# A hybrid attention kernel on eight cores: the exponentials of the first two steps of the long stage right behind their logarithms, the query projection by flagged weights, the last statistics block by block

## The chip, the cores and the metric

One Trainium2 chip, eight cores, one program on all of them. Two batches of 1024 tokens are computed; four cores share a batch, and each of them writes one quarter (256 tokens) of the output. There is no exchange between the cores: each computes the earlier stages for all 1024 tokens of its batch. The metric is the device time of the slowest core in microseconds (us).

## The reference, cut to what matters

Four residual blocks, each on a layer-normalised x of width 128:

```
x = x + attn_a(layernorm(x))   # 16 heads of 64, band of 16 tokens to each side, softmax
x = x + ffn(layernorm(x))      # sigmoid gate, squared relu, token shift
x = x + attn_b(layernorm(x))   # 16 heads of 8, no softmax (below)
x = x + ffn(layernorm(x))
```

and in attn_b, for each head:

```
q = elu(x @ Wq + bq) + 1 ; k = elu(x @ Wk + bk) + 1 ; v = x @ Wv + bv
num[i,j] = rope(q)[i] . rope(k)[j]      den[i,j] = q[i] . k[j]
out = sum_j (num / den)[i,j] * v[j]     then  out @ w_out + b_out
```

Every pair of tokens needs one reciprocal of den for each of the 16 heads.

## The kernel before, in words

The kernel is written engine by engine. Each engine runs its instructions in the order written, and semaphores (`wait_ge`, `then_inc`) order them against each other. The order is set by hand; there is no planner.

**Units.** From the second block on the tokens go in three units: unit 0 has blocks 0 to 3 of 128 tokens, unit 1 blocks 4 and 5, unit 2 blocks 6 and 7. `x3` holds the normalised input of attn_b with tokens along the free axis. ScalarE writes it unit by unit in `turned_mid(u)` (L1120), which counts `b_tev`. `norm_mid(u)` on VectorE (helper line L1392) precedes it, and TensorE's transposes `turn_mid(u)` (L770) stand between.

**Queries.** A core needs queries only for its own 257 columns. VectorE's `select_queries(quarter)` (L1470, L1473) sums the four quarters of x3, each times a flag `mine` (1 for the core's own quarter, 0 otherwise), into `x3q`. Three quarters are done after unit 1 and the last one after unit 2. Then TensorE's `project_queries` (L794) makes two products, q with the weights as they are (bank 0) and q with swapped columns for the rotary turn (bank 1). VectorE takes bank 0 twice (L1547, below and above zero), ScalarE applies the exponential (`exp_query(0)`, L1198), VectorE adds the parts (L1550) and masks them to the first quad (L1552, `mq_first`). Bank 1 goes through ScalarE's Identity (L1202, `qp_swap`), GpSimd's `turn_queries` (L518, L519), ScalarE's `exp_query(1)` (also L1198) and back to GpSimd (L522 to L527), which leaves the rotated queries in `q_rot`.

**The way of the rotated queries.** SyncE stores `q_rot` to DRAM in four DMAs (L411) and loads it back, spread over partitions, in eight (L415) as `rqx`. GpSimd's `gather(0)` and `gather(1)` (L535) wait for all eight. Behind them in GpSimd's queue stand `select_rows` (L503 to L513) and `features(2, ...)` (L481). Those features are the weights of the third quad's products.

**The long stage.** 32 steps, four quads of eight blocks. Step s has `den(s)` on TensorE (L921): eight recorded matmuls, three of the four rows of heads into banks 4 to 6, the fourth into bank 7 or 0. ScalarE inverts the three by `log(s)` (L1207) and `inverse(s)` (L1212, exp of minus the log). VectorE inverts the fourth by `divide(s)` (L1557, reciprocal). `z(s)` on TensorE (L960) multiplies these by the features and adds into banks 1 and 2. `den(s)` waits for `log(s-1)` and for `divide(s-2)`. `z(s)` waits for `inverse(s)`, `divide(s)`, and for the features of its quad: z(16) for `features(2, ...)`. In the steady part TensorE runs den(s+2), z(s), den(s+3), z(s+1) and so on.

**Fillers.** `stay_warm` (L592) issues bf16 matmuls of 512 columns on zeros into a bank nobody reads. Their numbers stand in `WARM_TAIL`, `WARM_DEN` and `WARM_END`.

**The end.** `last_outputs` (L941) adds the last two pairs of heads into the three blocks of `x4` (banks 3, 4 and 5). VectorE takes statistics (L1572, L1576), ScalarE the inverse root (L1238, L1240), VectorE normalises (L1581), TensorE transposes (L993), and the last feed-forward block follows. Between L941 and L993 TensorE's queue has 16 fillers.

Of the kernel before, what the change touches and what calls it, by code (L numbers as in the profile page):

```python
# [14 lines left out]
E = 128  # L15
NB, NT = 2, 1024
CORES = 8
QUARTERS = CORES // NB
# [40 lines left out]
WARM_TAIL = (6, 2, 12, 4, 3)  # L59
WARM_DEN = (3, 3)  # L60
# [96 lines left out]
def program(nc, ins, out_dram, xn_dram, rel_dram, rotated_dram):  # L157
    ctx = ExitStack()
    with ctx:
# [94 lines left out]
        r_buf = arena[:].rearrange("p (k h t) -> p k h t", k=BLK, h=ROWG)  # L254
        sm_flat = sm[:].rearrange("p a k w h -> p (a k w h)")
# [61 lines left out]
        x4_ps, out_stored = sems("x4_ps out_stored")  # L317
# [103 lines left out]
        def _(pool):  # L421
# [120 lines left out]
            for c in range(NC):  # L542
                for p in range(NP_ + 1):
                    if p < NP_:
                        sub_max(c * NP_ + p)
                    if (c, p) == (0, 2):
                        g.wait_ge(rm_in[2], 64)
                        add_mask(1, 1)
                    if (c, p) == (0, 3):
                        add_mask(3, 1)  # L550
                    if p >= 1:
                        norm(c * NP_ + p - 1)
                if c == 0:
                    prepare_weights()
                    for half in range(HALVES):
                        g.wait_ge(rm_in_late[half], 64)
                        for k in range(CB, BLK):
                            add_mask(k, half)
                    g.wait_ge(rm_pool, CB + HALVES * CB)
                    g.wait_ge(rm_dve, CB)  # L560
                    g.memset(idle_late, 0.0).then_inc(idle_zeroed, 1)
            rotation(0)
# [23 lines left out]
        def _(pe):  # L586
# [204 lines left out]
            def project_queries():  # L791
                t.wait_ge(x3_sel, QUARTERS)
                for k, w in enumerate((R["wqkv"][:, 0:E], R["wq_swap"])):
                    t.matmul(ps[:, k, 0:NQ], w, x3q, start=True, stop=True).then_inc(qp_ps, 1)  # L794
# [105 lines left out]
            value(2)  # L900
            stay_warm(idle_late, WARM_TAIL[2], 4)
# [3 lines left out]
            project_queries()  # L905
# [30 lines left out]
            def last_outputs():  # L936

                for p in range(NP_ - 2, NP_):
                    t.wait_ge(g_last, p - NP_ + 3)
                    for k in range(QSEL):  # L940
                        mm = t.matmul(x4[:, k, :], g_pad[:, p % 2, k * P:(k + 1) * P], wout[:, p, :], start=False, stop=(p == NP_ - 1))  # L941
                mm.then_inc(x4_ps, 1)
# [26 lines left out]
            t.wait_ge(mq_first, 1)  # L969
            den(0)  # L970
            stay_warm(idle_late, WARM_DEN[0], DVE_BANKS[1])
            den(1)
            t.wait_ge(qp_swap, 1)
            stay_warm(idle_late, WARM_DEN[1], Z_BANKS[0])
            t.wait_ge(b_v, len(UNITS))
            for s in range(STEPS_B):
                if s + 2 < STEPS_B:
                    den(s + 2)
                z(s)
                if s == 0:  # L980
                    turn_keys(2)
                quad, jb = divmod(s, BLK)
                if quad and jb in (3, 4):
                    if (quad, jb) == (1, 3):
                        t.wait_ge(key_kept, len(UNITS))
                    output(2 * (quad - 1) + jb - 3)
# [26 lines left out]
        def _(act):  # L1013
# [188 lines left out]
            a.activation(q_elu[:, 1, :], ps[:, 1, 0:NQ], ACT.Identity, bias=R["bq"][:, 1:2]).then_inc(qp_swap, 1)  # L1202
# [16 lines left out]
            log(0)  # L1219
            exp_neg(2)  # L1220
            log(1)
            inverse(0)
            exp_query(1)
            inverse(1)
            log(2)
            keep_keys(2)
            inverse(2)
            for s in range(3, STEPS_B):
                log(s)
                if s > BLK and s % BLK == 1:  # L1230
                    copy_sums(2 * (s // BLK - 1))
                    copy_sums(2 * (s // BLK - 1) + 1)
# [23 lines left out]
        def _(dve):  # L1256
# [208 lines left out]
            def select_queries(quarter):  # L1465

                mine = R["mine"][:, quarter:quarter + 1]
                src = x3[:, quarter * OWN:quarter * OWN + NQ]
                if quarter == 0:
                    d.tensor_scalar(x3q, src, mine, None, ALU.mult).then_inc(x3_sel, 1)  # L1470
                else:
                    d.wait_ge(x3_sel, quarter)
                    d.scalar_tensor_tensor(x3q, src, mine, x3q, ALU.mult, ALU.add).then_inc(x3_sel, 1)  # L1473

# [56 lines left out]
            d.wait_ge(b_tev, 2)  # L1531
            for quarter in range(QUARTERS - 1):
                select_queries(quarter)
# [8 lines left out]
            d.wait_ge(b_tev, 3)  # L1542
            select_queries(QUARTERS - 1)

            for dst, bound, signal in ((q_neg, ALU.min, qp_neg), (q_elu, ALU.max, qp_pos)):
                d.wait_ge(qp_ps, 1)
                d.tensor_scalar(dst[:, 0, :], ps[:, 0, 0:NQ], R["bq"][:, 0:1], 0.0, ALU.add, bound).then_inc(signal, 1)  # L1547
# [12 lines left out]
            divide(0)  # L1560
            elu_one(2)
            for s in range(1, STEPS_B):
                divide(s)
# [6 lines left out]
            d.wait_ge(x4_ps, 1)  # L1570
            for k in range(QSEL):
                ins_ = d.bn_stats(stat[:, k, :], x4[:, k, :])  # L1572
# [36 lines left out]
```

## Time and profile before

| | us |
|---|---|
| time, median of 3 runs | 233.71 (233.49 to 234.3) |
| the profiled execution's own time | 233.71 |
| its span, core 0 (slowest) | 231.9 |
| spans of the eight cores | 230.5 to 231.9 |
| TensorE busy in the span | 213.9 (92%) |
| VectorE busy | 156.1 (67%) |
| ScalarE busy | 134.7 (58%) |
| GpSimd busy | 102.2 (44%) |

The span goes from the first to the last instruction of a core; 1.8 us of the time lie around it. A busy TensorE includes the fillers, so its share says little about what bounds a stage. The waits at the stage's edges say it.

### The profile page before, as it was taken

The numbers are of one execution on the slowest core, as the hardware profiler recorded it, in microseconds if no ns is written. First come the engines' busy times: TensorE is split into PE (matmuls) and PEld (weight loads), VectorE is DVE, ScalarE is ACT, GpSimd is POOL, SyncE is SP. The second block draws the span as 40 slices with busy tenths as digits, with TensorE's granted clock in tenths as the row PEclk, the third lists the DMA queues.
The fourth block names the chain that finished last, engine by engine and source line by source line (L and its number), as shares of the span: only waits on it lengthen the run. The fifth ranks groups of instructions, "written<-read, shape, count | busy, mean of one in ns | idle before, by whom it ended". The sixth has DMA issues, their size and how long they took to land.

```text
span 231.9 us, 5040 instructions; the slowest of 8 cores (230.5 to 231.9 us)
## 1 busy us (share of the span) xinstructions
PE 213.9 (92%) x2017; PEld 145.1 (63%) x2020; DVE 156.1 (67%) x270; ACT 134.7 (58%) x228; POOL 102.2 (44%) x130
## 2 busy tenths in 40 slices
PE   7979999779989999999989997998999979999994
PEld 3754667556879976767789995554444434444652
DVE  5853759892511168889845546969999878898433
ACT  2316586466611138997832243539999788898212
POOL 4103059879078014555600900174997996020000
PEclk9999999999999999999999999999999999999999
DMA  5868699934997000000000000000060000000000
GB/s 155 245 186 216 150 288 262 176 96 147 220 205 111 3 0 3 0 3 0 4 3 0 0 3 1 0 0 3 23 175 9 1 0 3 0 3 0 3 0 23
DMA packets 12694, 15.77 MB, mean 68 GB/s; under 512 B 864, under 2 KB 9600, under 8 KB 12288
## 3 DMA queue, kind: packets, MB, share of 16 engines
q1 hardware_dynamic: 12672, 15.46, 28.3%
q8 instruction: 16, 0.26, 0.5%
q14 instruction: 6, 0.05, 0.1%
HBM read 12.49 MB, written 2.97 MB: 67 GB/s over the span
## 4 chain that ended last, share of the span: by engine, by line
PE 63%; POOL 10%; DVE 9%; ACT 8%; issue 4%; SPq 3%; DMA 3%; DVEq 0%; POOLq 0%; ACTq 0%
PE ps L721 13%; PE ps L711 7%; PE ps L658 6%; PE ps L654 6%; PE ps L960 5%; PE ps L675 4%; PE ps L921 3%; PE ps L623 3%; PE ps L592 3%; PE ps L689 2%; SPq L415 2%; ACT arena L1207 2%; DMA xw<-rotated 1%; ACT kt L1056 1%; POOL pt L481 1%
## 5 line engine op out<-in xcount | busy, mean ns | idle before, releaser
L1557 DVE RECIPROCAL arena<-ps 128x257 f32<-128x257 f32 x32 | 54.5, 1753 | 5.4 <-PE ps L921 5.4
L960 PE MATMUL ps<-arena,pt 128*64 128x257 f32 x256 | 34.6, 392 | 1.6 <-POOL pt L481 1.6
L721 PE MATMUL ps<-wvo,arena 128*128 128x128 f32 x256 | 30.8, 277 | 1.1 <-issue 1.1
L452 POOL TENSOR_TENSOR sm<-sm,mx 128x512 f32<-128x512 f32 x16 | 16.7, 1044 | 31.8 <-DVE mx L1343 31.5
L721 PEld LDWEIGHTS ps<-wvo,arena 128*128 128x128 f32 x256 | 29.4, 192 | 2.0 <-issue 1.3
L1207 ACT ACTIVATE arena<-ps 128x771 f32<-128x771 f32 x32 | 26.0, 812 | 6.6 <-PE ps L921 6.6
L1212 ACT ACTIVATE arena<-arena 128x771 f32<-128x771 f32 x32 | 27.1, 847 | 0.8
L960 PEld LDWEIGHTS ps<-arena,pt 128*64 128x64 f32 x256 | 15.7, 136 | 16.6 <-issue 11.3
L1356 DVE COPY arena<-ps 128x512 f32<-128x512 f32 x16 | 10.9, 685 | 19.7 <-PE ps L711 19.7
L921 PE MATMUL ps<-xw,kbuf 32*128 32x257 f32 x256 | 22.9, 427 | 1.2 <-ACT arena L1207 1.2
L447 POOL TENSOR_TENSOR rm<-rm,mask 128x512 f32<-128x512 f32 x12 | 13.5, 1149 | 22.2 <-DMA rm<-relative 22.2
L711 PE MATMUL ps<-pt,xw 64*128 64x128 f32 x256 | 17.7, 282 | 1.0 <-ACT pt L1067 0.7
L921 PEld LDWEIGHTS ps<-xw,kbuf 32*128 32x128 f32 x256 | 10.0, 183 | 13.6 <-ACT arena L1207 10.0
L658 PEld LDWEIGHTS ps<-xT,band 128*128 128x128 f32 x64 | 11.7, 190 | 10.6 <-issue 4.5
L654 PE MATMUL ps<-xT,band 128*128 128x512 f32 x32 | 17.5, 628 | 0.8 <-ACT xT L1038 0.8
L481 POOL TENSOR_TENSOR pt<-late 128x512 f32<-128x512 f32 (+2 forms) x24 | 17.8, 773 | 0.5 <-POOL late L474 0.2
L658 PE MATMUL ps<-xT,band 128*128 128x272 f32 x64 | 17.7, 399 | 0.2
L711 PEld LDWEIGHTS ps<-pt,xw 64*128 64x128 f32 x256 | 15.4, 187 | 3.3 <-issue 1.7
L1077 ACT COPY arena<-ps 128x512 f32<-128x512 f32 x16 | 9.4, 586 | 13.9 <-PE ps L711 13.8
L468 POOL TENSOR_TENSOR late<-kbuf,rest_in 128x256 f32<-128x256 f32 (+1 forms) x3 | 2.7, 913 | 27.7 <-DVE kbuf L1463 27.7
L1056 ACT COPY kt<-ps 64x544 f32<-64x544 f32 x22 | 13.3, 606 | 2.4 <-PE ps L658 2.1
L1339 DVE TENSOR_TENSOR sm<-ps,rm 128x512 f32<-128x512 f32 x16 | 10.8, 674 | 5.0 <-PE ps L675 3.9
(192 smaller groups left out, 356.5 us busy)
## 6 DMA issues: line engine op xcount, KB each, us to landing
rm<-relative SPq DMA_DIRECT2D x12, 256.0 KB, 6.0
xw<-normalised SPq DMA_DIRECT2D x4, 512.0 KB, 11.8
relative<-fbuf SPq DMA_DIRECT2D x6, 264.0 KB, 2.6
rest_in<-in_rest SPq DMA_DIRECT2D x1, 1543.5 KB, 16.1
band<-in_band SPq DMA_DIRECT2D x1, 1028.0 KB, 9.2
xw<-rotated SPq DMA_DIRECT2D x8, 128.5 KB, 3.0
rm<-relative SPq DMA_DIRECT2D x8, 128.0 KB, 3.5
arena<-in_value SPq DMA_DIRECT2D x1, 1024.0 KB, 11.7
```

Source lines behind the costliest of these rows:

```text
L452: g.tensor_tensor(sm[:, n % 2], sm[:, n % 2], over_window, ALU.subtract).then_inc(sub_done, 1)
L481: ins_ = g.tensor_tensor(wf[:, quad % 2, r, first:first + n], rk[:, first:first + n, at].unsqueeze(3).broadcast_to([P, n, DB, DB]), v_tok[ ...
L654: t.matmul(ps[:, 0, :], wq[:, p * P:(p + 1) * P], xT[:, HALO + c * CH:HALO + (c + 1) * CH], start=True, stop=True).then_inc(q_ps, 1)
L658: mm = t.matmul(ps[:, 1 + k, 0:KH], wk[:, p * P:(p + 1) * P], xT[:, c * CH + k * KH:c * CH + (k + 1) * KH], start=True, stop=True)
L711: mm = t.matmul(ps[:, STEP_BANKS[c][v % 2] + par, w * P:(w + 1) * P].rearrange("p (g t) -> p g t", t=SUB), xwin[rows, c, win, :], pt[rows, ...
L721: mm = t.matmul(ps[:, Y_BANKS[c * 2 + k // 2], (k % 2) * P:(k % 2 + 1) * P], zh[:, h, k * P:(k + 1) * P], wvo[:, h, :], start=(h == 0), st ...
L921: mm = t.matmul(ps[:, bank, 0:NQ], kT[rows, jb * P:(jb + 1) * P], mq[rows, quad, :], start=True, stop=True)
L960: mm = t.matmul(ps[h * D:(h + 1) * D, Z_BANKS[pair], 0:NQ], wf[:, quad % 2, r, jb].rearrange("p a d -> p (a d)"), r_buf[:, jb, r, :], star ...
L1056: ins_ = a.copy(kt_bufs[buf][rows, par, :].rearrange("p (a t) -> p a t", a=2), ps[rows, 1:3, 0:KH])
L1207: a.activation(r_buf[:, jb, 0:ACT_ROWS, :], ps[:, ACT_BANK:ACT_BANK + ACT_ROWS, 0:NQ], ACT.Ln).then_inc(ln_done, 1)
L1212: a.activation(v, v, ACT.Exp, scale=-1.0).then_inc(r_act, 1)
L1557: d.reciprocal(r_buf[:, s % BLK, ACT_ROWS, :], ps[:, DVE_BANKS[s % 2], 0:NQ]).then_inc(r_dve, 1)
```

## The change

`QUERY_BANKS = (5, 6)` replaces banks 0 and 1 for the queries, and the filler counts change. GpSimd makes the query weights times the flag of each quarter (`own_w`, eight operations of 128x128) at the end of its softmax work. TensorE multiplies each quarter of x3 by the weights of that quarter and adds all four in PSUM. VectorE's selection is gone. On ScalarE the order of the first steps changes, on TensorE the first two z stand ahead of the den two steps later, `turn_keys(2)` and `keep_keys(2)` come later, and on VectorE `divide(1)` stands ahead of `elu_one(2)`. The statistics at the end wait block by block.

```diff
-WARM_TAIL = (6, 2, 12, 4, 3)
-WARM_DEN = (3, 3)
+WARM_TAIL = (6, 2, 0, 2, 3)
+QUERY_BANKS = (5, 6)
+WARM_DEN = (3,)
@@ GpSimd, ahead of rotation(0)
+            g.wait_ge(s_added, NC * NP_)
+            for quarter in range(QUARTERS):
+                for k, w in enumerate((R["wqkv"][:, 0:E], R["wq_swap"])):
+                    ins_ = g.tensor_scalar(own_w[:, quarter, k], w, R["mine"][:, quarter:quarter + 1], None, ALU.mult)
+            ins_.then_inc(own_w_done, 1)
             rotation(0)
@@ TensorE
-            def project_queries():
-                t.wait_ge(x3_sel, QUARTERS)
-                for k, w in enumerate((R["wqkv"][:, 0:E], R["wq_swap"])):
-                    t.matmul(ps[:, k, 0:NQ], w, x3q, start=True, stop=True).then_inc(qp_ps, 1)
+            def project_queries(quarter):
+                for k in range(2):
+                    mm = t.matmul(ps[:, QUERY_BANKS[k], 0:NQ], own_w[:, quarter, k, :], x3[:, quarter * OWN:quarter * OWN + NQ],
+                                  start=(quarter == 0), stop=(quarter == QUARTERS - 1))
+                    if quarter == QUARTERS - 1:
+                        mm.then_inc(qp_ps, 1)
...
             value(2)
+            t.wait_ge(own_w_done, 1)
+            for quarter in range(QUARTERS - 1):
+                project_queries(quarter)
             stay_warm(idle_late, WARM_TAIL[2], 4)
             turn_keys(1)
             turn_mid(2)
             stay_warm(idle_late, WARM_TAIL[3], 4)
-            project_queries()
+            t.wait_ge(b_tev, len(UNITS))
+            project_queries(QUARTERS - 1)
             project(2)
...
             t.wait_ge(mq_first, 1)
+            t.wait_ge(qp_swap, 1)
             den(0)
             stay_warm(idle_late, WARM_DEN[0], DVE_BANKS[1])
             den(1)
-            t.wait_ge(qp_swap, 1)
-            stay_warm(idle_late, WARM_DEN[1], Z_BANKS[0])
             t.wait_ge(b_v, len(UNITS))
             for s in range(STEPS_B):
+                if s < 2:
+                    z(s)
                 if s + 2 < STEPS_B:
                     den(s + 2)
-                z(s)
-                if s == 0:
+                if s >= 2:
+                    z(s)
+                if s == 2:
                     turn_keys(2)
@@ TensorE, last_outputs: x4_ps is counted after each block of the last pair
@@ ScalarE
             log(0)
+            inverse(0)
+            log(1)
+            inverse(1)
             exp_neg(2)
-            log(1)
-            inverse(0)
+            log(2)
             exp_query(1)
-            inverse(1)
-            log(2)
-            keep_keys(2)
             inverse(2)
             for s in range(3, STEPS_B):
                 log(s)
+                if s == 4:
+                    keep_keys(2)
@@ VectorE
-            d.wait_ge(b_tev, 2)
-            for quarter in range(QUARTERS - 1):
-                select_queries(quarter)
...
             norm_mid(2)
-            d.wait_ge(b_tev, 3)
-            select_queries(QUARTERS - 1)
...
             divide(0)
+            divide(1)
             elu_one(2)
-            for s in range(1, STEPS_B):
+            for s in range(2, STEPS_B):
                 divide(s)
...
-            d.wait_ge(x4_ps, 1)
             for k in range(QSEL):
+                d.wait_ge(x4_ps, k + 1)
                 ins_ = d.bn_stats(stat[:, k, :], x4[:, k, :])
```

## Rows read from the trace of the kernel before

**Rows 1.** Page, the span in 40 slices: granted TensorE clock in tenths.
```profile
PEclk9999999999999999999999999999999999999999
```

**Rows 2.** Chain of waits on core 0, 150 to 192 us: start, length, what.
```profile
188.53 1.08 POOL pt L481
```

**Rows 3.** Timeline of TensorE, long stage: start, busy us, engine, line, operation, count [idle before].
```profile
152.43 1.13 PE L794 MATMUL ps<-qt,rest_in 128*128 128x257 f32 x4 [0.18 <-DVE qt L1473]
...
155.17 0.72 PE L921 MATMUL ps<-xw,kbuf 32*128 32x257 f32 x8
...
156.80 0.72 PE L921 MATMUL ps<-xw,kbuf 32*128 32x257 f32 x8 [0.16 <-ACT arena L1207]
...
189.85 1.09 PE L960 MATMUL ps<-arena,pt 128*64 128x257 f32 x8 [1.62 <-POOL pt L481]
190.87 0.72 PE L921 MATMUL ps<-xw,kbuf 32*128 32x257 f32 x8
```

**Rows 4.** Timeline of GpSimd, 127 to 176 us.
```profile
127.06 1.27 POOL L468 TENSOR_TENSOR late<-kbuf,rest_in 128x512 f32<-128x512 f32 x1 [11.91 <-DVE kbuf L1463]
...
159.57 0.74 POOL L522 TENSOR_TENSOR pr<-pr,sm 128x257 f32<-128x257 f32 x1 [3.31 <-ACT sm L1198]
...
175.20 1.42 POOL L535 TENSOR_TENSOR kt<-kt,xw 128x257 f32<-128x257 f32 x2 [1.25 <-DMA xw<-rotated]
```

**Rows 5.** Timeline of ScalarE, 151 to 163 us.
```profile
151.43 0.37 ACT L1120 COPY x<-ps 128x256 f32<-128x256 f32 x1 [0.77 <-PE ps L770]
...
155.94 0.81 ACT L1207 ACTIVATE arena<-ps 128x771 f32<-128x771 f32 x1 [1.46 <-PE ps L921]
...
157.57 0.81 ACT L1207 ACTIVATE arena<-ps 128x771 f32<-128x771 f32 x1 [0.52 <-PE ps L921]
158.28 0.84 ACT L1212 ACTIVATE arena<-arena 128x771 f32<-128x771 f32 x1
159.01 0.41 ACT L1198 ACTIVATE sm<-sm 128x257 f32<-128x257 f32 x1
...
161.75 0.82 ACT L1207 ACTIVATE arena<-ps 128x771 f32<-128x771 f32 x1
162.60 0.85 ACT L1212 ACTIVATE arena<-arena 128x771 f32<-128x771 f32 x1
```

**Rows 6.** Timeline of TensorE, 147 to 151 us.
```profile
147.28 2.75 PE L592 MATMUL ps<-mask 128*128 128x512 bf16 x12
...
150.96 0.44 PE L770 MATMUL ps<-ident,fbuf 128*128 128x128 f32 x2 [0.70 <-DVE fbuf L1392]
```

**Rows 7.** Timeline of VectorE, 153 to 158 us.
```profile
153.17 0.49 DVE L1547 TENSOR_SCALAR sm<-ps,rest_in 128x257 f32<-128x257 f32 x1 [0.79 <-PE ps L794]
...
156.21 1.75 DVE L1557 RECIPROCAL arena<-ps 128x257 f32<-128x257 f32 x1
```

**Rows 8.** Groups of GpSimd by shape: count, busy us, mean ns.
```profile
L438 POOL TENSOR_SCALAR mixed_w<-rest_in 128x128 f32<-128x128 f32 x2 | 1.2, 605 | 0.1
```

**Rows 9.** Timelines of VectorE (four rows) and TensorE (one), 115 to 151 us.
```profile
115.95 1.10 DVE L1392 TENSOR_SCALAR fbuf<-x_tok,mv,rstd 128x128 f32<-128x128 f32 x4
117.76 0.69 DVE L1356 COPY arena<-ps 128x512 f32<-128x512 f32 x1 [0.71 <-PE ps L711]
...
131.60 1.15 DVE L1392 TENSOR_SCALAR fbuf<-fbuf,mv,rstd 128x128 f32<-128x128 f32 x2
...
149.94 0.96 DVE L1392 TENSOR_SCALAR fbuf<-x_tok,mv,rstd 128x128 f32<-128x128 f32 x2
...
119.03 2.17 PE L721 MATMUL ps<-wvo,arena 128*128 128x128 f32 x18
```

**Rows 10.** Timelines of VectorE (two rows) and TensorE (one), 220 to 224 us.
```profile
220.70 0.69 DVE L1572 BATCH_NORM_STATS2 stat<-ps 128x6 f32<-128x128 f32 x3 [1.26 <-PE ps L941]
...
222.42 1.05 DVE L1581 TENSOR_SCALAR fbuf<-ps,mv,rstd 128x128 f32<-128x128 f32 x3 [0.67 <-ACT rstd L1240]
...
223.95 0.49 PE L993 MATMUL ps<-ident,fbuf 128*128 128x128 f32 x3
```

More of the change, by code:

```diff
@@ L254, in program @@
         r_buf = arena[:].rearrange("p (k h t) -> p k h t", k=BLK, h=ROWG)
+        own_w = rm[:].rearrange("p k a w h -> p (k a w h)")[:, 0:QUARTERS * 2 * E].rearrange("p (i a e) -> p i a e", i=QUARTERS, a=2)
         sm_flat = sm[:].rearrange("p a k w h -> p (a k w h)")
@@ L316, in program @@
             "wf_done den_a den_d ln_done r_act r_dve z_ps z_ev g_done g_last o_ps o_ev")
-        x4_ps, out_stored = sems("x4_ps out_stored")
+        x4_ps, out_stored, own_w_done = sems("x4_ps out_stored own_w_done")
         LAST = len(UNITS) + 1
@@ L941, in last_outputs @@
                         mm = t.matmul(x4[:, k, :], g_pad[:, p % 2, k * P:(k + 1) * P], wout[:, p, :], start=False, stop=(p == NP_ - 1))
-                mm.then_inc(x4_ps, 1)
+                        if p == NP_ - 1:
+                            mm.then_inc(x4_ps, 1)
             def z(s):
@@ L1201, in _ @@
             a.wait_ge(qp_ps, 2)
-            a.activation(q_elu[:, 1, :], ps[:, 1, 0:NQ], ACT.Identity, bias=R["bq"][:, 1:2]).then_inc(qp_swap, 1)
+            a.activation(q_elu[:, 1, :], ps[:, QUERY_BANKS[1], 0:NQ], ACT.Identity, bias=R["bq"][:, 1:2]).then_inc(qp_swap, 1)
             def log(s):
@@ L1463, in elu_one @@
                 d.scalar_tensor_tensor(kf[:, at], kf[:, at], 0.0, kneg[:, at], ALU.max, ALU.add).then_inc(b_elu, 1)
[L1465 to L1473, printed above, removed]
             for c in range(NC):
@@ L1541, in _ @@
             norm_mid(2)
-            d.wait_ge(b_tev, 3)
-            select_queries(QUARTERS - 1)
             for dst, bound, signal in ((q_neg, ALU.min, qp_neg), (q_elu, ALU.max, qp_pos)):
                 d.wait_ge(qp_ps, 1)
-                d.tensor_scalar(dst[:, 0, :], ps[:, 0, 0:NQ], R["bq"][:, 0:1], 0.0, ALU.add, bound).then_inc(signal, 1)
+                d.tensor_scalar(dst[:, 0, :], ps[:, QUERY_BANKS[0], 0:NQ], R["bq"][:, 0:1], 0.0, ALU.add, bound).then_inc(signal, 1)
             d.wait_ge(qp_pos, 1)
```

## The prediction

> **What bounds the kernel now.** I read the page first: TensorE has work nearly everywhere and its granted clock stays at the upper level, 2.4 GHz, in every slice [rows 1]. Next the chain of waits over the long stage, which is where the reader learns most. It does not run along TensorE there. It leaves the first steps at ScalarE's exp_query(1), goes through GpSimd's L522 to L527, through SyncE's stores and loads of the rotated queries, back to GpSimd, and ends in the features of the third quad at 188.53 [rows 2]. Then TensorE's timeline: z(16) starts at 189.85 after an idle time of 1.62 us released by GpSimd L481 [rows 3]. So whatever TensorE, ScalarE or VectorE gain or lose in steps 0 to 15, up to 1.62 us of loss and any amount of gain, ends in that wait. The stage's end follows features(2), and this follows exp_query(1). Last GpSimd's timeline: from L522 at 159.57 to gather(0) at 175.20 are 15.63 us, and the 1.25 us idle before the gather, released by the DMA, say that the round through DRAM sets it, not the work between (rotation, features) [rows 4]. From the gather on GpSimd works without a gap until 189.61.
>
> The question for the change is thus one number: when does GpSimd's L522 start? In the kernel before it is 159.57, and exp_query(1), which releases it, starts at 159.01 [rows 5], 0.56 earlier.
>
> **The query part, a gain ahead of the stage.** Before, x3 of unit 2 is copied from 151.43 to 151.80 [rows 5]. VectorE adds the last quarter, and TensorE's projection starts at 152.43 [rows 3]. The change drops that addition, so the last quarter's matmuls can start right behind the copy. Log(0) on ScalarE ended at 156.75 and den(1), which waited for it, started at 156.80 [rows 3, 5]; with the same distance or slightly more I take 151.87: 0.56 earlier. The matmuls of the last quarter are as many and as long as before (two products of 257 columns), hence VectorE's L1547 at 152.61 instead of 153.17 [rows 7], and everything up to den(0), log(0) and divide(0) moves with it: den(0) 154.61, log(0) 155.38, divide(0) 155.65 (before 155.17, 155.94 and 156.21) [rows 3, 5, 7]. The added wait of den(0) for qp_swap costs nothing: ScalarE's Identity is over a good half microsecond before mq_first, which den(0) waits for anyway.
>
> Does TensorE's queue let it start then? The first three quarters add six products. By the projection's own row, two products 1.13 us busy, the next start 0.98 later, they take 2.94 to 3.39 us, in the place of twelve fillers of 2.75 us from 147.28 on. That ends at 150.2 to 150.7, then turn_keys(1) with some 0.3 us, and the transposes of unit 2 are due at 150.96, after a wait for VectorE of 0.70 [rows 6]. It fits, with 0 to 0.4 us to spare; I take no cost, the other end is 0.3 us late. Two fillers instead of four behind it (about 0.2 us each) end before 151.87. The three additions dropped after unit 1 give VectorE 1.4 us back, but the step behind them waits for TensorE's key product and the value product stands behind fillers, so I take 0 (bounds 0 and -0.1).
>
> **The flagged weights on GpSimd.** Eight operations of 128x128, at 605 ns by its nearest row [rows 8], are 4.8 us. GpSimd is idle for 11.91 us ahead of rotation(0) at 127.06, that is from 115.15 [rows 4], so they end by 120, 7 us before it. What they can cost is VectorE's time. In the same stretch VectorE has norm_mid(0), four operations in 1.10 us from 115.95, 0.275 each. Beside GpSimd work, two of the same operations took 1.15 and 0.96 us, that is 0.60 and 0.41 longer than two at 0.275 [rows 9]. The mean of the four, 0.25 each, puts norm_mid(0)'s end from 117.05 to 118.05. The next one in VectorE's queue, the copy of the fifth step (0.69 us, due at 117.76), ends at 118.74, and TensorE needs it at 119.03 for its products of L721 [rows 9]. So it is covered with 0.3 us to spare, and I take 0. At the other end each of the four operations waits a whole GpSimd operation of 0.605: the norm ends at 119.47, the copy at 120.16, L721 starts 1.2 us late, and TensorE is gapless from there on, so that all of it would reach the end. The Trainium skill, "SBUF — State Buffer", section "Who interferes with whom", has a rule for this: VectorE's second port pair is GpSimd's only one, a tensor_scalar in a two-port mode takes it for its whole length, and the loser blocks fully. By the rule alone the alternation, 1.2 us, would be the sum; the two lengthened rows say that VectorE loses less than a whole operation each time.
>
> **The first steps of the long stage, new order.** By hand from the shifted starts, with these distances: den start to log start 0.77 (155.17 to 155.94), log to its own inverse 0.85 (161.75 to 162.60), inverse to an unrelated next one 0.73 (158.28 to 159.01), log to an unrelated next one 0.71 (157.57 to 158.28) [rows 3, 5]. z to the next matmul 1.02 (189.85 to 190.87), reciprocal 1.75 [rows 3, 7].
> ScalarE: log(0) 155.38, inverse(0) 156.23, log(1) 157.03 (den(1) at 156.24 releases it at 157.01), inverse(1) 157.88, exp_neg(2) 158.61.
> VectorE: divide(0) 155.65 to 157.40.
> TensorE: z(0) waits for divide(0), not for inverse(0), which is over at 157.07: start 157.45. den(2) now stands behind z(0): 158.47.
> ScalarE: log(2) = 158.47 + 0.77 = 159.24. exp_query(1) stands behind log(2) now, 0.71 later: 159.95.
> Before it was 159.01. So exp_query(1) starts 0.94 us later in spite of the 0.56 gained, because it has been moved behind inverse(1), exp_neg(2) and log(2), and log(2) is itself held by a den(2) behind a z(0) behind a reciprocal. Bounds: if TensorE never held log(2) it would follow exp_neg(2) by 0.31, at 158.92, and exp_query(1) at 159.63, 0.62 later than before; if the transposes are 0.3 late, 1.24 later.
>
> L522 starts at 160.51 and all behind it is the same: the SyncE round, the gathers, select_rows, features(2), z(16) at 190.79.
>
> What the order gives back on the other engines is small and lost. z(0) starts at 157.45, where before it waited for inverse(0), over at 159.12 [rows 5]. But den(4) now stands ahead of z(2) and waits for log(3) (to about 161.85), turn_keys(2) stands behind z(2), keep_keys(2) makes ScalarE wait for it after log(4), and by the same distances den(6) comes within 0.1 us of where it was. z(16) would find TensorE ready at 188.2 in both (189.85 less 1.62). The wait there grows from 1.62 to about 2.6 us. Rotation(2) and the later features are also 0.9 later; z(6) needs the former at 167.6 and starts near 169.8, z(8) needs features(1) at 173.1 and starts at 173.2: covered.
>
> **The end.** The last pair's three blocks are each ready one pair of passes apart, so two of the three statistics (0.23 each) would move forward, 0.4 us. They don't reach the end: VectorE finishes normalising at 223.47 and TensorE transposes only at 223.95 [rows 10], because the 16 fillers that start with the last output product are still in its queue. I take 0; the other end is a gain of 0.4.
>
> **Sum.** -0.56 (queries) + 1.50 (exp_query(1) later within the new order) + 0 + 0 + 0 = +0.94 us on the span of 231.9. The profiled execution took 233.71, which is also the median of the runs shown; forecast 233.71 + 0.94 = 234.65, rounded to 234.6. A measurement of this kernel tells about 0.3% (0.7 us) from no change.
>
> **Rivals.**
> A. The gain of the query part is carried to the end: -0.56 gives 233.15, faster. It is what the stage's own engines would show if TensorE's work set the end: a span that starts earlier ends earlier. It decides only if features(2) end before TensorE is ready at 188.2, 1.4 us earlier than the 189.61 of now. Against it stands the 1.62 us wait itself; for it that the round through DRAM (15.63 us here) is the only part with much spread. Chance 0.10.
> B. The round takes up the delay: stores and loads started 0.94 later land at nearly the same time, 233.7 to 234.2, no change. For it speaks that most of the 15.63 us is DMA work that no engine's instruction shows; against, that SyncE issues them one behind the other from the moment q_rot is there. Chance 0.12.
> C. The port between VectorE and GpSimd costs what the alternation gives, up to 1.2 more: 235.8. Chance 0.12.
> D. With 12 + 2 + 3 fillers gone and new gaps of 0.5 to 1.0 us around z(0) and den(4), the granted clock falls to 1.2 GHz for a stretch. A step of 1.67 us would take up to twice that; two such steps cost 3.3, the grown wait of 2.6 at z(16) swallows most, 235.3. Against it: the clock stayed up through the gap of 1.62 us [rows 1, 3]. Chance 0.03.
> The forecast has 0.63, with a range of its own of 234.2 to 235.0 (bounds 0.62 and 1.24, the spread of the round).
>
> **Chances.** Faster by over 0.3%: A, 0.10. Within: B and a part of the forecast below 234.4 (0.10), 0.22. Slower: 0.68. Range 233.6 to 235.6: it leaves out A and the far end of C.
>
> **What would show it.** exp_query(1) behind log(2) near 159.9; L522 near 160.5; gather(0) some 15 to 16 us later; z(16) with an idle time of about 2.6 released by L481; the projection's last quarter at 151.9; four L1392 near 116 taking about 2 us with L721 still at 119.0; L993 right behind fillers. It would be wrong if L522 came before 159.6, if z(16) had no wait, or if L721 at 119 were late.

## The result and the profile after

The changed kernel takes 236.95 us (median of three executions, 236.16 to 237.55) against 233.6 before. The ratio is 1.014, 95% interval 1.009 to 1.019. The comparison leaves out one execution in which a whole die ran at a low clock throughout. The forecast was 234.6 with a range up to 235.6: the side was right, the size was under a third of what came.

The profiled execution took 237.55, its slowest core is core 3. Spans and mean granted clock of the cores:

```profile
core 2: 233.0 us, clock 1.000
core 3: 235.7 us, clock 0.983
core 4: 231.6 us, clock 1.000
core 6: 233.6 us, clock 0.989
```

Before, all eight stood at 0.999 or 1.000. Now the two longest cores are the two with the lower clock. The page of core 3 says where, in slices of 5.9 us. Its answer before is [rows 1]:

```profile
PEclk9999999999999999999999999999999967999998
```

TensorE's timeline on core 3 around z(16), which answers to [rows 3]:

```profile
187.54 0.72 PE L936 MATMUL ps<-xw,kbuf 32*128 32x257 f32 x8
190.80 1.98 PE L976 MATMUL ps<-arena,pt 128*64 128x257 f32 x8 [2.54 <-POOL pt L484]
192.71 1.24 PE L936 MATMUL ps<-xw,kbuf 32*128 32x257 f32 x8
193.88 1.98 PE L976 MATMUL ps<-arena,pt 128*64 128x257 f32 x8
195.79 1.24 PE L936 MATMUL ps<-xw,kbuf 32*128 32x257 f32 x8
196.96 1.09 PE L976 MATMUL ps<-arena,pt 128*64 128x257 f32 x8
```

z(16) starts at 190.80 where 190.79 was forecast, after a wait of 2.54. Then two steps run at about half speed: z takes 1.98 instead of 1.09, den 1.24 instead of 0.72. From 190.80 to 196.96 pass 6.16 us for work that needs 3.34 (two times 1.02 and 0.65). That is 2.82 us. The windows view of core 3 has the clock itself (length, busy of PE, PEld, DVE, ACT, POOL with counts, PEclk, DMA):

```profile
186.00:190.80 4.80, 2.26 (x25) 1.02 (x25) 4.12 (x3) 4.33 (x7) 4.80 (x6) 0.93 0.00 0
190.80:196.90 6.10, 6.10 (x32) 2.62 (x32) 1.77 (x1) 1.66 (x2) 5.04 (x6) 0.50 0.01 3
196.90:203.00 6.10, 6.10 (x56) 2.98 (x52) 5.20 (x3) 4.95 (x6) 0.00 (x0) 1.00 0.00 0
```

The clock falls at the end of the wait (0.93 in the window that holds it), stays at the lower level, 1.2 GHz, for six microseconds of continuous work, and is back. The difference of the spans is then accounted for: 235.7 - 231.9 = 3.8, of which 0.95 are the later z(16) and 2.82 the clock.

The other cores say the same, whatever the origin of their time axes. From the start of z(16) to the end of the span are 42.1 us on all eight cores before and on the six cores of the changed kernel that kept their clock. On core 3 they are 44.9, on core 6 43.7, where the low stretch was shorter. The longest core at full clock is core 2 with 233.0, close to the 232.8 that the forecast gives as a span.

The clock isn't all of the loss, though. In the third of the three executions (236.16 us) the slowest core had a mean clock of 1.000 and a span of 234.4, which is 1.6 above the forecast span. By the 42.1 us its z(16) started near 192.3, an estimate; no trace of that execution shows what made it so late.

A wait of the same length doesn't always do it. Core 4, same execution:

```profile
189.47 1.09 PE L976 MATMUL ps<-arena,pt 128*64 128x257 f32 x8 [2.60 <-POOL pt L484]
190.49 0.72 PE L936 MATMUL ps<-xw,kbuf 32*128 32x257 f32 x8
```

It waited 2.60 and ran on at full clock. Of the eight cores, with waits from 1.65 to 2.60, the clock of two fell (2.54 and 2.45). The time is that of the slowest core, so one core is enough.

The ScalarE and GpSimd timelines of core 3, which answer to [rows 4, 5]:

```profile
155.30 0.81 ACT L1225 ACTIVATE arena<-ps 128x771 f32<-128x771 f32 x1 [1.46 <-PE ps L936]
...
159.36 0.81 ACT L1225 ACTIVATE arena<-ps 128x771 f32<-128x771 f32 x1 [0.43 <-PE ps L936]
160.07 0.41 ACT L1216 ACTIVATE sm<-sm 128x257 f32<-128x257 f32 x1
...
160.62 0.73 POOL L525 TENSOR_TENSOR pr<-pr,sm 128x257 f32<-128x257 f32 x1 [5.00 <-ACT sm L1216]
...
176.17 1.42 POOL L538 TENSOR_TENSOR kt<-kt,xw 128x257 f32<-128x257 f32 x2 [1.19 <-DMA xw<-rotated]
```

The first and second rows are log(0) and log(2), the third is exp_query(1). Log(0) is 0.64 earlier than before, exp_query(1) 1.06 later, and the 15.55 us from L525 to gather(0) are as long as before (15.63). L484, L525, L538, L936, L976, L1216 and L1225 are the lines that were L481, L522, L535, L921, L960, L1198 and L1207.

### The profile page after: what moved, and what is told of

Read it like the earlier page. It is cut to its first block, busy times and chain, and to the rows that moved or that the text cites. A ratio compares the mean times of both kernels' runs of the same rounds, so it can differ in the third digit from the quotient of the medians.

```text
span 235.7 us, 5036 instructions; the slowest of 8 cores (230.8 to 235.7 us)
## 1 busy us (share of the span) xinstructions
PE 216.5 (92%) x2015; PEld 147.1 (62%) x2015; DVE 154.6 (66%) x266; ACT 134.9 (57%) x228; POOL 106.9 (45%) x138
## 4 chain that ended last, share of the span: by engine, by line
PE 64%; POOL 10%; DVE 9%; ACT 7%; issue 4%; SPq 3%; DMA 3%; DVEq 0%; POOLq 0%; ACTq 0%
PE ps L729 13%; PE ps L719 7%; PE ps L976 6%; PE ps L666 6%; PE ps L662 6%; PE ps L683 4%; PE ps L600 4%; PE ps L936 4%; PE ps L631 3%; PE ps L697 2%; SPq L418 2%; DMA xw<-rotated 2%; POOL pt L484 1%; ACT kt L1074 1%; ACT arena L1225 1%
## 5 line engine op out<-in xcount | busy, mean ns | idle before, releaser
L976 PE MATMUL ps<-arena,pt 128*64 128x257 f32 x256 | 36.4, 408 | 3.3 <-POOL pt L484 2.5
L1225 ACT ACTIVATE arena<-ps 128x771 f32<-128x771 f32 x32 | 26.0, 813 | 10.2 <-PE ps L936 10.2
L729 PE MATMUL ps<-wvo,arena 128*128 128x128 f32 x256 | 30.8, 277 | 0.6 <-issue 0.6
L729 PEld LDWEIGHTS ps<-wvo,arena 128*128 128x128 f32 x256 | 29.4, 192 | 1.4 <-issue 0.8
L976 PEld LDWEIGHTS ps<-arena,pt 128*64 128x64 f32 x256 | 16.4, 141 | 19.3 <-issue 11.9
L936 PE MATMUL ps<-xw,kbuf 32*128 32x257 f32 x256 | 24.0, 445 | 1.8 <-ACT arena L1225 1.7
L936 PEld LDWEIGHTS ps<-xw,kbuf 32*128 32x128 f32 x256 | 10.4, 190 | 14.9 <-ACT arena L1225 10.2
L484 POOL TENSOR_TENSOR pt<-late 128x512 f32<-128x512 f32 (+2 forms) x24 | 17.8, 773 | 0.5 <-POOL late L477 0.2
L719 PEld LDWEIGHTS ps<-pt,xw 64*128 64x128 f32 x256 | 15.4, 187 | 3.3 <-issue 1.7
```

The lines of the kernel that those rows point to most:

```text
L484: ins_ = g.tensor_tensor(wf[:, quad % 2, r, first:first + n], rk[:, first:first + n, at].unsqueeze(3).broadcast_to([P, n, DB, DB]), v_tok[ ...
L719: mm = t.matmul(ps[:, STEP_BANKS[c][v % 2] + par, w * P:(w + 1) * P].rearrange("p (g t) -> p g t", t=SUB), xwin[rows, c, win, :], pt[rows, ...
L729: mm = t.matmul(ps[:, Y_BANKS[c * 2 + k // 2], (k % 2) * P:(k % 2 + 1) * P], zh[:, h, k * P:(k + 1) * P], wvo[:, h, :], start=(h == 0), st ...
L936: mm = t.matmul(ps[:, bank, 0:NQ], kT[rows, jb * P:(jb + 1) * P], mq[rows, quad, :], start=True, stop=True)
L976: mm = t.matmul(ps[h * D:(h + 1) * D, Z_BANKS[pair], 0:NQ], wf[:, quad % 2, r, jb].rearrange("p a d -> p (a d)"), r_buf[:, jb, r, :], star ...
L1225: a.activation(r_buf[:, jb, 0:ACT_ROWS, :], ps[:, ACT_BANK:ACT_BANK + ACT_ROWS, 0:NQ], ACT.Ln).then_inc(ln_done, 1)
```

## The experiments

Theory 1: exp_query(1) is late, so z(16) is late; the wait before it has grown, and behind a wait of that length TensorE's clock falls on some cores. Rivals: fewer fillers at the start of the stage cost the clock (theory 2), the new order of z, den and keep_keys costs time itself (theory 3), or the query part does. Ratios are to the kernel before, run beside it on the same chip, with 95% intervals. The changed kernel itself was not timed again beside these runs, so its 1.014 is compared across two sets of executions. Where an experiment counts cores, it counts those whose mean clock over the whole span is below 0.995; for executions without a trace that doesn't say where in the span the clock was low.

**1. The changed kernel with exp_query(1) early.**

```diff
 log(0)
 inverse(0)
+exp_query(1)
 log(1)
 inverse(1)
 exp_neg(2)
 log(2)
-exp_query(1)
 inverse(2)
```

> The changed kernel with one edit: exp_query(1) stands right behind inverse(0) on ScalarE instead of behind log(2). Theory 1 (the changed kernel is slow because exp_query(1) is 1 us later, which moves z(16), and the wait there, grown to 2.1 to 2.6 us, lets TensorE's granted clock fall on some cores): GpSimd's turn of the queries starts some 3 us earlier, z(16)'s wait falls from about 2.5 us to under 0.5, no slices below full clock behind it, time about 232.2. Theory 2 (fewer fillers around the start of the long stage cost the clock, wherever exp_query(1) stands): low clock stretches remain on some cores and the time stays above 235. Theory 3 (the order of z, den and keep_keys costs the stage): z(16) starts later than 188.2 with no wait, time about 234.

Measured: 232.88, ratio 0.995 (0.992 to 0.998). One instruction moved, and the changed kernel is below the one before. No core in 11 executions had a mean clock below 0.995 (0 of 88), so theory 2 falls: the fillers at the stage's start are as few as in the changed kernel. In the traced execution no core has a wait at z(16) of even half a microsecond. Its slowest core, 1, has the features end at 187.69 and z(16) right behind TensorE's den:

```profile
183.54 4.15 POOL L484 TENSOR_TENSOR pt<-late 128x512 f32<-128x512 f32 x4
...
187.68 0.72 PE L936 MATMUL ps<-xw,kbuf 32*128 32x257 f32 x8
188.32 1.09 PE L976 MATMUL ps<-arena,pt 128*64 128x257 f32 x8
```

The time is 0.7 above what I expected; see run 9 for the part that is the order's own.

**2. The changed kernel with the wait filled.**

```diff
+if s == 2 * BLK:
+    t.wait_ge(z_ev, 3)
+    stay_warm(idle_late, 11, Z_BANKS[0])
 z(s)
```

> The changed kernel with eleven fillers (2.4 us of matmuls on zeros) ahead of z(16), in the place of TensorE's wait; nothing else is moved. Theory 1 (two parts: 0.9 us from the later exp_query(1), the rest from the clock that falls after the wait): z(16) starts where it did, near 190.8 on core 3, and the granted clock stays at 1.00 behind it on all cores, time about 234.6, spans within 1 us of each other. If the clock falls for another reason than the idle time there, stretches at 0.5 remain and the time stays near 237.

Measured: 235.12 in the median of 11 executions beside 233.71 in the median of 27, ratio 1.004 (1.002 to 1.007), no core of 88 below 0.995. The medians differ by 1.4 us, 0.6%; the ratio is lower because the kernel before has some long executions of its own (run 7). TensorE's timeline on its slowest core:

```profile
188.13 0.72 PE L936 MATMUL ps<-xw,kbuf 32*128 32x257 f32 x8
188.78 2.55 PE L600 MATMUL ps<-mask 128*128 128x512 bf16 x11
191.25 1.09 PE L976 MATMUL ps<-arena,pt 128*64 128x257 f32 x8
```

With the pause filled the clock stays, and by the ratios 1.0% of the 1.4% loss is gone. What is left, 0.4%, holds the later z(16) and an excess of mine: on this core the gather was at 175.78, so z(16) could have started 14.6 us later, at 190.4, and the fillers held it until 191.25. The shift of 0.94 alone is therefore within the interval, but not measured to better than that.

**3. The kernel before with exp_query(1) late.**

```diff
 inverse(0)
-exp_query(1)
 inverse(1)
 log(2)
+exp_query(1)
```

> The kernel before with one edit: exp_query(1) behind log(2) on ScalarE, inverse(1) ahead of it. Everything else as before, fillers too. Theory 1: exp_query(1) starts 1.4 us later, so does GpSimd's chain, and z(16) waits about 3.0 us instead of 1.6; time at least 235.0, and with the clock falling to half on some cores 236 to 238. If the delay of that one instruction were not the cause of the loss: within 0.5 us of before.

Measured: 237.94, ratio 1.016 (1.013 to 1.020), in 5 executions; in every one the slowest core had a mean clock of 0.993 or less. The timelines of ScalarE and TensorE on the slowest core, 6:

```profile
159.77 0.80 ACT L1207 ACTIVATE arena<-ps 128x771 f32<-128x771 f32 x1
160.46 0.42 ACT L1198 ACTIVATE sm<-sm 128x257 f32<-128x257 f32 x1
...
187.75 0.72 PE L921 MATMUL ps<-xw,kbuf 32*128 32x257 f32 x8
191.55 1.98 PE L960 MATMUL ps<-arena,pt 128*64 128x257 f32 x8 [3.09 <-POOL pt L481]
193.47 1.24 PE L921 MATMUL ps<-xw,kbuf 32*128 32x257 f32 x8
```

The old kernel, its fillers and its queries untouched, and one instruction two places later on ScalarE costs 4.2 us. The fall is the same as in the changed kernel: 1.98 and 1.24 behind a wait of 3.09. The five cores that fell in this trace needed 43.7 to 45.0 us from z(16) to the end, the other three 42.1. It also answers rival B: over the eight cores L522 is 1.66 us later in the mean than before and gather(0) is 1.66 later, so the round through DRAM takes up none of the delay.

**4. The kernel before with the query part alone.** The own_w operations, project_queries(quarter), QUERY_BANKS and WARM_TAIL of the diff; nothing of the order or the statistics.

> The kernel before with the query part of the change alone (flagged weights on GpSimd, three quarters ahead, banks 5 and 6, the filler counts 0 and 2 around them); the order of the long stage and the statistics as before. By my sum: log(0) and exp_query(1) 0.6 us earlier, z(16) 0.6 us earlier, time 233.0 (0.6 less than before). If the queries' new way costs something that the order hid, the time is that of before or above. If the filler counts cost the clock, stretches below 1.00 appear between 150 and 165 us.

Measured: 235.45, ratio 1.006 (1.003 to 1.009). I expected 233.0. Core 1 of the profiled execution, GpSimd and TensorE:

```profile
158.13 0.74 POOL L525 TENSOR_TENSOR pr<-pr,sm 128x257 f32<-128x257 f32 x1 [3.31 <-ACT sm L1213]
174.69 1.42 POOL L538 TENSOR_TENSOR kt<-kt,xw 128x257 f32<-128x257 f32 x2 [2.17 <-DMA xw<-rotated]
...
189.32 1.09 PE L975 MATMUL ps<-arena,pt 128*64 128x257 f32 x8 [2.54 <-POOL pt L484]
190.34 1.24 PE L936 MATMUL ps<-xw,kbuf 32*128 32x257 f32 x8
191.51 1.98 PE L975 MATMUL ps<-arena,pt 128*64 128x257 f32 x8
```

The queries do start earlier (L525 at 158.13), but on this core the way from L525 to gather(0) took 16.56 us, on three others 16.0 to 16.6, on the rest 14.4 to 15.6. A wait of 2.54 followed and the clock fell again: 18 of 80 cores in ten executions were below 0.995, and the slowest core was one of them in seven. Whether the query part lengthens the round stays open within a few tenths. Its mean over the eight cores is 15.65 us here and between 14.7 and 15.9 in eight other traces with the query part, against 15.0 to 15.4 in seven without it; but the longest single round, 16.64, is in the first trace of run 10, which has no query part.

**5. The kernel before with select_rows behind the features of the third quad.**

```diff
 gather(pair)
-if pair == 1:
-    select_rows()
 if pair % 2 and pair // 2 + 2 < QUADS:
     features(pair // 2 + 2, 0, BLK)
+if pair == 3:
+    select_rows()
```

> The kernel before with one edit: select_rows stands behind gather(3) and its features instead of behind gather(1), so features(2) follow gather(1) directly. By the theory that z(16) waits for GpSimd's chain: the features end near 181, 9 us earlier, the wait of 0.7 to 2.1 us at z(16) is gone, TensorE runs the stage without it and the time is 1.6 less, 232.1, with less spread between executions. If TensorE's work alone set the stage's end: no change.

Measured: 233.0 in the median of seven executions beside 234.28, ratio 0.994 (0.990 to 0.997). That is 1.3 less, where 1.6 was expected. Timelines of GpSimd and TensorE on its slowest core:

```profile
176.87 4.15 POOL L481 TENSOR_TENSOR pt<-late 128x512 f32<-128x512 f32 x4
188.04 1.23 POOL L535 TENSOR_TENSOR kt<-kt,xw 128x257 f32<-128x257 f32 x2 [7.03 <-ACT kt L1217]
...
188.43 1.09 PE L960 MATMUL ps<-arena,pt 128*64 128x257 f32 x8
```

The features(2) end at 181.0, and z(16) at 188.43 has no wait. The reading that the chain, not TensorE's work, set the third quad's start holds for the kernel before. One core of 56 was still below 0.995; it was the slowest of the longest of these executions (234.2), and no trace shows where it fell. In the repeat under run 9 it was one of 88.

**6. The query part with eleven fillers at z(16).** Edits of runs 4 and 2 together.

> The query part alone (as in the run b_queries, 235.5) with eleven fillers ahead of z(16) in the place of the wait. Theory 1 (b_queries loses by the clock that falls after a wait of about 2.5 us at z(16)): the clock stays up on all cores and the time falls from 235.5 to 233.2 to 233.9, by the cores' rounds through DRAM. If b_queries loses by something in the query part itself: the time stays near 235.5.

Measured: 234.77, ratio 1.002 (0.998 to 1.005); no core of 64 below 0.995. The clock stayed up, the time came out above my range: on the slowest core the fillers ended in a z(16) at 191.17, while its gather at 174.71 would have allowed 189.35. The control was too strong.

**7. The kernel before with seven fillers at z(16).** As in run 2, on the kernel before.

> The kernel before with seven fillers (1.5 us) ahead of z(16) in the place of the wait. Theory 1: before's median execution has no fallen clock there (wait 0.7 to 2.1 us), so the time stays, 233.7, but its long executions (up to 236.3) go. If the fillers themselves cost time: above 234.

Measured: ratio 1.000 (0.996 to 1.004), 234.45 in five executions beside 234.28. No core of 40 was below 0.995. The expectation that the long executions go wasn't tested: there are too few. The kernel before falls too, however: in the 27 executions beside runs 1 to 4, 8 of 216 cores were below 0.995, and the slowest core was one of them in seven. It stood near the edge already. The share differed between the four chips on which the kernel before ran, one set of executions each: beside these 8 of 216 there were 6 of 120, 21 of 160 and 1 of 160.

**8. The query part with six fillers at z(16).**

> The query part alone with six fillers (1.3 us) ahead of z(16) instead of eleven, so that they no longer outlast the wait. Theory 1: b_queries lost by the fallen clock behind the wait; with six fillers no core falls and nothing is held beyond the features: 0 to 0.6 below before. If the loss is in the query part itself (its round through DRAM longer, say): above before although the clock stays up.

Measured: 233.67 in nine executions, ratio 0.999 (0.996 to 1.002). The time is that of the kernel before, but the expectation that no core falls was missed: one core of 72 had a mean clock of 0.993, and a further execution, which these numbers leave out, took 236.9 with a core at 0.985. On this chip the kernel before had one core of 160 below 0.995, and the query part without fillers was not run there. So it isn't shown that the six fillers are what removed the loss of run 4; run 6, with 0 of 64 where the kernel before had 6 of 120, is the stronger evidence. The gain of 0.6 that I expected lies within the interval, as does zero.

**9. The query part and the new order, where nothing waits at z(16).** Two comparisons. First the query part with select_rows late, and select_rows late alone:

> The query part with select_rows behind gather(3), so that nothing waits at z(16); it differs from the next run in the query part alone. By my first step (every start from log(0) on 0.56 to 0.64 earlier): 0.6 us faster than the next run. If the query part's gain is not there: equal.

> select_rows behind gather(3) on the kernel before, once more, as the partner of the run ahead of it: ratio to before near 0.994.

Measured: 232.33, ratio 0.9935 (0.991 to 0.996), and 233.09, ratio 0.9957 (0.994 to 0.998). The medians are 0.76 apart, the intervals overlap: the direction is that of the 0.6 forecast, the size not settled by the times. The traces settle it up to log(0). Cores reach the stage up to 3 us apart, but the distance from the end of the copy of x3 to log(0) is free of that: 4.12 to 4.14 us on all eight cores without the query part, 3.55 to 3.56 on all eight with it, which is 0.57 less.

Then a version that takes select_rows late, the query part, the statistics block by block and 11 fillers (WARM_END second entry 9) behind the last output products, on the old order, run twice, and the same on the new order:

> The query part on the order of the long stage of before, select_rows behind gather(3), the statistics block by block, and 11 instead of 16 fillers behind the last output products. Sum from the spans: 0.56 (queries) + 1.6 (no wait at z(16)) + 0.85 (five fillers of 0.215 less; VectorE's normalising then ends about when they do) = 3.0 less than before, time 230.7. The rival, that the query part or fewer fillers cost the clock elsewhere: above 232, with stretches below 1.00.

> The same kernel as in the run best (query part, order of the long stage as before, select_rows behind gather(3), statistics block by block, 11 fillers behind the last output products), timed again beside the next one and on other executions. From the run best: ratio near 0.988, time 230.7 to 231.5.

> The changed kernel with select_rows behind gather(3) and 11 fillers behind the last output products: it differs from best_again only in the order of the first steps of the long stage. The traces put den(6) 10.0 us behind log(0) in the old order and 10.6 to 10.7 in the new one. If that distance is now open to the end (nothing waits at z(16)): 0.6 to 0.7 us slower than best_again. If the order costs nothing: equal.

Measured: 231.53, ratio 0.988 (0.978 to 0.997) from three executions, where 230.7 was expected; again 232.01, ratio 0.987 (0.983 to 0.992); new order 232.63, ratio 0.990 (0.986 to 0.994). TensorE's timelines of the start of the stage, first the old order (best_again), den(0) to den(6):

```profile
155.51 0.72 PE L936 MATMUL ps<-xw,kbuf 32*128 32x257 f32 x8
...
162.97 0.71 PE L936 MATMUL ps<-xw,kbuf 32*128 32x257 f32 x8
...
166.30 0.72 PE L936 MATMUL ps<-xw,kbuf 32*128 32x257 f32 x8
```

and the new order (best_new_order):

```profile
155.38 0.72 PE L936 MATMUL ps<-xw,kbuf 32*128 32x257 f32 x8
...
162.81 0.72 PE L936 MATMUL ps<-xw,kbuf 32*128 32x257 f32 x8 [0.99 <-ACT arena L1225]
...
166.82 0.72 PE L936 MATMUL ps<-xw,kbuf 32*128 32x257 f32 x8 [0.25 <-ACT arena L1225]
```

The rows are den(0), den(4) and den(6). From den(0) to den(6) the old order takes 10.79, the new one 11.44, and the same to within 0.01 on all eight cores of each trace. Theory 3 is right for 0.65 us in the traces; the medians are 0.62 apart, but the intervals of the times overlap. In the changed kernel the wait at z(16) hides this cost; in run 1, where that wait was gone, it shows.

**10. The statistics alone, and with fewer fillers.**

```diff
-mm.then_inc(x4_ps, 1)
+if p == NP_ - 1:
+    mm.then_inc(x4_ps, 1)
...
-d.wait_ge(x4_ps, 1)
 for k in range(QSEL):
+    d.wait_ge(x4_ps, k + 1)
     ins_ = d.bn_stats(stat[:, k, :], x4[:, k, :])
...
-WARM_END = (2, 14, 3, 3)     # in the second run only
+WARM_END = (2, 9, 3, 3)
```

> The kernel before with the statistics of the last stage block by block, nothing else. VectorE's normalising ends 0.4 us earlier, TensorE's transposes still start 4.9 us behind the first of the last output products, because 16 fillers stand between: time as before. If the fillers did not hold them: 0.4 less.

> As b_stats, with 11 fillers in the place of 16. The fillers end 1.08 us earlier (5 of 0.215), normalising ends 4.0 us behind the first of the last output products: the transposes start 0.85 earlier and the time falls by 0.85, to 232.9. If a shorter row of fillers lets the clock fall in the last block: no gain or a loss, with less than 1.00 in the last 8 us.

Measured: ratio 1.0005 (0.997 to 1.004) and 0.996 (0.993 to 0.999). The statistics alone, VectorE and TensorE (L941 the last output products, L994 the transposes):

```profile
221.24 0.75 DVE L1573 BATCH_NORM_STATS2 stat<-ps 128x6 f32<-128x128 f32 x3 [0.82 <-PE ps L941]
...
223.01 1.05 DVE L1582 TENSOR_SCALAR fbuf<-ps,mv,rstd 128x128 f32<-128x128 f32 x3 [0.67 <-ACT rstd L1241]
...
220.04 1.60 PE L941 MATMUL ps<-rest_in,kt 128*128 128x128 f32 x12
221.49 3.62 PE L592 MATMUL ps<-mask 128*128 128x512 bf16 x16
224.94 0.49 PE L994 MATMUL ps<-ident,fbuf 128*128 128x128 f32 x3
```

The output products of the kernel before, and the transposes (L994) with 11 fillers:

```profile
219.06 1.60 PE L941 MATMUL ps<-rest_in,kt 128*128 128x128 f32 x12
...
219.46 1.60 PE L941 MATMUL ps<-rest_in,kt 128*128 128x128 f32 x12
223.53 0.55 PE L994 MATMUL ps<-ident,fbuf 128*128 128x128 f32 x3
```

The statistics start 1.20 behind the output products instead of 1.64 [rows 10 for the start before], the normalising ends at 224.06, and the transposes start at 224.94 all the same, 4.90 behind the output products (before 4.89). With 11 fillers they start 4.07 behind them, right after the normalising, and 0.9 us comes out, with an interval from 0.1 to 1.6. The slowest core of that trace, 1, had a mean clock of 0.993, and not by z(16): its granted clock fell near 45 us, behind two pauses of 1.36 and 1.18 in the first block (0.86 from 42 to 46, 0.72 from 46 to 50).

## Why the prediction was right in its chain and wrong in its size

**The forecast stages.** On core 3 log(0) came at 155.30 (155.38 forecast), den(2) at 158.59 (158.47), log(2) at 159.36 (159.24), exp_query(1) at 160.07 (159.95), L525 at 160.62 (160.51), z(16) at 190.80 (190.79). The query's last quarter started at 151.80 (151.87). Runs 1 and 3 show from both sides that this one instruction carries the result. That z(16) was hit to 0.01 is luck. It started between 188.7 and 190.9 on the eight cores, because they reach the stage at different times and their rounds differ, and one term was too small. From log(0) to exp_query(1) were 3.07 us before; the sum had 4.57, measured are 4.76 to 4.77 on every core. The 0.2 lie behind divide(0): I had z(0) start 0.05 after it, and it started 2.27 after log(0) where 2.07 was forecast. The new order therefore moved exp_query(1) by 1.70 and not 1.50, and with the 0.57 of the queries (0.56 forecast) the shift is 1.12 in the place of 0.94.

**The step that failed** is the term behind z(16). I had the wait grow from 1.62 to about 2.6 us and let it end there, at no cost, and the sum has no entry for it. Measured, it cost 2.82 us on core 3 and 1.6 on core 6, and nothing on the other six. I had the clock only as rival D, with the wrong place (the gaps at z(0) and den(4), where it stayed up) and the wrong trust: "the clock stayed up through the gap of 1.62 us" was read as saying something of 2.6. And I let the grown wait swallow a loss, though it was the largest pause in TensorE's timeline (the next is 1.35 us on core 0 before) and my own sum had just made it 1 us longer. Runs 2 and 3 show it: fill the pause and the clock stays on all 88 cores; lengthen it in the old kernel and it falls on 23 of 40, where it had fallen on 8 of 216.

**The new order.** I said den(6) would be within 0.1 us of where it was. In absolute time that came true, 165.98 against 165.95 by the trace, but it means that the query part's 0.6 us was spent there. I had not put it down as a cost since the wait hid it, and it was hidden in this kernel. Run 9 has it in the open.

**The flagged weights.** I took 0 and gave their port rival 0.12. The rows of core 3, which answer to [rows 8, 9]:

```profile
115.88 1.16 DVE L1411 TENSOR_SCALAR fbuf<-x_tok,mv,rstd 128x128 f32<-128x128 f32 x4
...
115.07 4.77 POOL L568 TENSOR_SCALAR rm<-rest_in 128x128 f32<-128x128 f32 x8
...
118.97 2.29 PE L729 MATMUL ps<-wvo,arena 128*128 128x128 f32 x19
```

Eight operations took 4.77 us (4.8 forecast). VectorE's four beside them took 1.16 instead of 1.10: not the 0.25 each that I had expected, and nothing like an alternation. The rule of the Trainium skill, "SBUF — State Buffer", section "Who interferes with whom", that the loser of the port blocks for a whole instruction, did not show between these two kinds of operation; whether VectorE's form was in a two-port mode here, no run shows. The two lengthened rows that I had taken for a bound [rows 9], 0.58 and 0.48 for one operation instead of 0.275, stood beside GpSimd's tensor_tensor operations. The new ones are tensor_scalar, so they weren't the same case. L729 was not late.

**The statistics** came as forecast in run 10: 0.4 earlier on VectorE and none of it at the end, held by the fillers.

## What to carry to other kernels

When a sum says that a loss ends in an existing wait of TensorE, price the longer pause as well, on the slowest of the cores: its clock may fall for several microseconds of work behind it. Look in each execution's clocks, not only in the one profiled, for how often the kernel is there already (7 of 27 executions here before the change, 11 of 20 on another chip). The better repair is not to fill the pause but to take its cause away: here almost nine microseconds of work that nobody needed yet stood in GpSimd's queue ahead of the features that TensorE waited for.

## What the runs showed of the hardware that I had not expected

The pause behind which the clock fell is not sharply set, and a pause is not enough to tell. In the kernel before's profiled execution no core fell, with waits from 0.69 to 2.14 us. In the late exp_query(1) run a core fell after 1.80 and two did not after 2.67 and 2.70; in the changed kernel one did after 2.54 and one did not after 2.60. What decides between them is open. The cost came in two sizes. Of the nine cores that fell at z(16) in the traces of the changed kernel and of runs 3 and 4, six took 43.7 us from z(16) to the end of the span and three 44.9 to 45.0, where cores at full clock took 42.1. So a fall cost about 1.6 or 2.9 us.

The round of the rotated queries through DRAM, same instructions and same bytes, took between 14.4 and 16.6 us from core to core of one execution (run 4). The slowest core counts, and a longer round makes the pause longer, so this spread raises the chance that one of eight falls; how much of the risk it makes was not measured. Why it varies was not tried.
